# One block of rows for a layer's weights, loaded in six parts over six passes

**Trace summary.** One profiled execution on the slowest core, in us unless ns is written; L12 is line 12 of the kernel. 1 busy time (PEld: TensorE's weight loads), 2 busy tenths in 40 slices (PEclk: granted clock), 3 DMA queues, 4 the chain that ended last, 5 costly groups with the idle time before them and its releaser, 6 DMA issues.

```text
span 5229.9 us, 199479 instructions
## 1 busy us (share of the span) xinstructions
PE 4267.3 (82%) x63995; PEld 2892.6 (55%) x63995; DVE 4701.0 (90%) x18196; ACT 3681.0 (70%) x8186; POOL 2480.1 (47%) x3033
## 2 busy tenths in 40 slices
PE   6999999999999735555555555559999999999998
PEld 4666667666766413333333333336666666666666
DVE  6989889898989579999999999968989898989898
ACT  4666666666666548888888888846766666666666
POOL 4656555555555113333333333325556555555554
PEclk8999999999999855555555555569999999999999
DMA  4333433334333121111111111114333433343433
GB/s 126 91 106 89 109 101 88 105 96 116 87 105 96 47 56 46 46 46 46 46 43 44 45 46 46 46 34 113 96 104 86 118 96 105 87 115 96 109 89 88
DMA packets 236535, 425.15 MB, mean 81 GB/s; under 512 B 66554, under 2 KB 89936, under 8 KB 234644
## 3 DMA queue, kind: packets, MB, share of 16 engines
q1 hardware_dynamic: 236436, 423.68, 30.0%
HBM read 313.20 MB, written 110.36 MB: 81 GB/s over the span
## 4 chain that ended last, share of the span: by engine, by line
DVE 27%; PE 26%; issue 6%; ACT 2%; DVEq 2%; POOL 1%; POOLq 0%; ACTq 0%
DVE arena L1119 16%; PE rings L541 8%; DVE arena L1126 6%; PE rings L552 3%; PE psM L619 3%; PE psX L572 3%; PE psX L602 2%; DVE arena L1010 2%; PE psM L645 2%; PE psM L654 1%; DVE arena L976 1%; DVE arena L1008 1%; PE rings L584 1%; DVEq L1118 1%; PE psX L565 1%
## 5 line engine op out<-in xcount | busy, mean ns | idle before, releaser
L892 ACT ACTIVATE arena<-arena 128x32 f32<-128x32 f32 x4096 | 1318.7, 322 | 262.2 <-DVE arena L1126 241.9
L431 POOL TENSOR_TENSOR arena<-arena 128x512 f32<-128x512 f32 x784 | 976.0, 1274 | 891.9 <-DVE arena L976 891.9
L976 DVE TENSOR_TENSOR arena<-rings,rope_tab 128x512 f32<-128x512 f32 x1600 | 992.7, 682 | 206.7 <-ACT arena L786 205.1
L541 PE MATMUL rings<-wqkv,arena 128*128 (+1 forms) x2400 | 1168.7, 610 | 10.4 <-ACT xres L765 7.2
L439 POOL TENSOR_TENSOR arena<-arena 128x1024 f32<-128x1024 f32 x392 | 738.2, 1904 | 592.6 <-DVE arena L949 592.3
L765 ACT ACTIVATE arena<-rings 128x512 f32<-128x512 f32 x815 | 447.4, 599 | 565.9 <-PE rings L552 463.2
L493 POOL TENSOR_TENSOR arena<-arena 128x128 f32<-128x128 f32 x1024 | 441.3, 431 | 646.7 <-ACT arena L892 636.8
L786 ACT ACTIVATE arena<-rings 128x512 f32<-128x512 f32 x800 | 478.0, 597 | 262.4 <-PE rings L541 250.3
L702 PE MATMUL rings<-arena 4*128 (+1 forms) x516 | 313.2, 708 | 393.4 <-DMA arena<-kq_dram 382.9
L541 PEld LDWEIGHTS rings<-wqkv,arena 128*128 128x128 f32 x2400 | 415.0, 191 | 333.7 <-issue 303.8
L702 PE MATMUL psM<-arena 4*128 (+1 forms) x516 | 312.4, 707 | 301.9 <-DVE arena L1126 301.9
(11 more groups left out here) (130 smaller groups left out, 7516.3 us busy)
## 6 DMA issues: line engine op xcount, KB each, us to landing
arena<-v_dram SPq DMA_DIRECT2D x784, 256.0 KB, 4.8
v_dram<-v_al SPq DMA_DIRECT2D x200, 512.0 KB, 2.9
arena<-kq_dram SPq DMA_DIRECT2D x516, 128.0 KB, 2.5
wqkv<-in_ffn_Wqkv SPq DMA_DIRECT2D x13, 1536.0 KB
wo<-in_ffn_Wo SPq DMA_DIRECT2D x52, 128.0 KB
w<-in_ffn_W SPq DMA_DIRECT2D x13, 341.0 KB
kq_dram<-arena SPq DMA_DIRECT2D x64, 64.0 KB, 2.0
arena<-kq_dram SPq DMA_DIRECT2D x129, 16.0 KB
```

The lines of the kernel that those rows point to most:

```text
L431: ins = pool.tensor_tensor(dst[:, :, a:a + h], dst[:, :, a:a + h], src[:, :, h - a:DH - a], ALU.add)
L541: pe.matmul(bank if name != "v" else bank.rearrange("p (k d) -> p k d", d=DH), xs[:, b, :], w, start=True, stop=True).then_inc(done[name, ...
L892: act.activation(hist[:, s, g, 0:RN], arg[:, g, :], ACT.Tanh, scale=betas[:, s // BLOCK, 0, s % BLOCK, g:g + 1]).then_inc(state, 1)
L976: ins = dv.tensor_tensor(dst[:, b, at:at + BANK].rearrange("p (h d) -> p h d", d=DH), src, tab, ALU.mult)
```

**Timings so far.**

| what | us |
|---|---|
| median of three runs | 5230.49 |
| the profiled execution, its own time | 5231.83 |
| span of the profile | 5229.9 |
| TensorE busy | 4267.3 (82%) |
| VectorE busy | 4701.0 (90%) |
| first pass of each layer, phase 0 | 41.20, 36.83, 40.51, 36.83, 41.03, 36.01 |
| first pass of each layer, phase 1 | 38.07, 38.85, 38.17, 39.17, 37.66, 37.81 |
| last pass ahead of the third and the fifth layer | 37.09, 37.14 and 37.07, 37.22 |
| any other pass of even layers, of odd layers | 33.86, 34.07 |

**Reference program.**

```python
def _L0_ffn_ref(x, Wqkv, q_scale, k_scale, Wo, ln_g, ln_b, W1, b1, W2, b2):
    for i in range(6):
        x = attn_layer(shift_tokens(x), Wqkv[i], q_scale[i], k_scale[i], Wo[i]) + x
        x = ffn_layer(shift_tokens(x), ln_g[i], ln_b[i], W1[i], b1[i], W2[i], b2[i]) + x
    return x

x = L0_attn_x
x = x + 0.5 * _L0_ffn_ref(_layernorm(x), ...)     # FFN stack, phase 0
x = x + _L0_attn_ref(_layernorm(x), ...)          # recurrence
x = x + 0.5 * _L0_ffn_ref(_layernorm(x), ...)     # FFN stack, phase 1
```

**Modification.** On the host, all weights and vectors of a layer are put side by side into one block of 128 rows and 5,298 columns. In SBUF one tile holds it, and the former tiles become views of that tile. A layer is loaded by six transfers of 883 columns each. One is requested at the head of each of the first six passes of the layer ahead; the last two passes have none. The wait for the end of the previous layer stays ahead of the first. At the start of the kernel all six are requested together. Cut to its core:

```diff
+WIDTHS = {"wqkv": 3 * INNER, "wo": PAIRS * DIM, "w1": 2 * FF, "w2": len(FF_CUTS) * DIM, "cols": N_COLS, "scales": 2 * DH}
+AT = {name: sum(list(WIDTHS.values())[:n]) for n, name in enumerate(WIDTHS)}
+SIXTHS = 6
+SIXTH = -(-sum(WIDTHS.values()) // SIXTHS)
...
-        wqkv = sb("wqkv", [DIM, 2, 3 * INNER])
-        wo = sb("wo", [P, 2, PAIRS, DIM])
...
+        layer_w = sb("layer_w", [P, 2, SIXTHS * SIXTH])
+        wqkv, wo, w1, w2, cols, scales = (layer_w[:, :, AT[name]:AT[name] + n] for name, n in WIDTHS.items())
...
-        W_DMAS = 13
+        W_DMAS = SIXTHS
...
-            def load_layer(l, half):
...
+            def load_sixth(l, half, n):
+                at = bass.ds(n * SIXTH, SIXTH)
+                sp.dma_start(layer_w[:, bass.ds(half, 1), at], layer_in[bass.ds(l, 1), :, at].rearrange("l p n -> p l n")).then_inc(in_w, 16)
...
-            load_layer(0, 0)
+            for n in range(SIXTHS):
+                load_sixth(0, 0, n)
...
                     await_(sp, "down", 0, ph, l * POS - 1)
                     sp.wait_ge(in_w, loads_of(ph, l))
-                    load_layer((l + 1) % layers, (l + 1) % 2)
-                    with sp.Fori(0, POS) as p:
+                    sp.sem_inc(apart_sp, 1)
+                    with sp.Fori(0, SIXTHS) as p:
+                        load_sixth((l + 1) % layers, (l + 1) % 2, p)
+                        for name, b, ahead in SP_ORDER:
+                            steps[name](ph, l * POS + p + ahead, b)
+
+                    with sp.Fori(SIXTHS, POS) as p:
                         for name, b, ahead in SP_ORDER:
                             steps[name](ph, l * POS + p + ahead, b)
```

More of the change, by code:

```diff
@@ L92, with build @@
 ARENA = 26852
-def build(nc, x, tables, mask, ident_in, spread_in, cols_in, W_in, W_k, W_v, W_q, W_beta, b_beta, W_out,
-          Wqkv, q_scale, k_scale, Wo, W1, W2, b2, out, layers=LAYERS, phases=2):
+def build(nc, x, tables, mask, ident_in, spread_in, W_in, W_k, W_v, W_q, W_beta, b_beta, W_out,
+          layer_in, out, layers=LAYERS, phases=2):
     B, T, _ = x.shape
@@ L132, in build @@
         xmid = sb("xmid", [P, B, T + 1])
-        wqkv = sb("wqkv", [DIM, 2, 3 * INNER])
-        wo = sb("wo", [P, 2, PAIRS, DIM])
[L135 to L138, removed]
+        layer_w = sb("layer_w", [P, 2, SIXTHS * SIXTH])
+        wqkv, wo, w1, w2, cols, scales = (layer_w[:, :, AT[name]:AT[name] + n] for name, n in WIDTHS.items())
+        wo = wo.rearrange("p o (c n) -> p o c n", n=DIM)
+        w2 = w2.rearrange("p o (j n) -> p o j n", n=DIM)
+        scales = scales.rearrange("p o (t d) -> p o t d", d=DH)
         rope_base = sb("rope_base", [P, POS, 4, DH])
@@ L1234, in spread_matrix, with layer_blocks, put @@
     return np.repeat(np.eye(P // RN, dtype=np.float32), RN, axis=1)
-def ffn_columns(ln_g, ln_b, b1):
-    cols = np.zeros((ln_g.shape[0], P, N_COLS), np.float32)
-    cols[:, :, 0], cols[:, :, 1] = ln_g, ln_b
+def layer_blocks(w_qkv, w_o, w_1, w_2, b_2, ln_g, ln_b, b_1, q_scale, k_scale):
+    layers = w_qkv.shape[0]
+    block = np.zeros((layers, P, SIXTHS * SIXTH), np.float32)
+    def put(name, rows, z):
+        block[:, rows, AT[name]:AT[name] + z.shape[-1]] = z
+    put("wqkv", slice(0, P), w_qkv)
+    put("wo", slice(0, P), w_o.reshape(layers, PAIRS // 2, 2, 2, DH, DIM).transpose(0, 2, 4, 3, 1, 5).reshape(layers, P, PAIRS * DIM))
+    put("w1", slice(0, P), w_1)
+    at = AT["w2"]
+    for j, (a, z) in enumerate(FF_CUTS):
+        block[:, 0:z - a, at + j * DIM:at + (j + 1) * DIM] = w_2[:, a:z]
+    block[:, z - a, at + j * DIM:at + (j + 1) * DIM] = b_2
+    at = AT["cols"]
+    block[:, :, at], block[:, :, at + 1] = ln_g, ln_b
     for h in range(2):
         for j, (a, z) in enumerate(FF_CUTS):
-            cols[:, 0:z - a, 2 + 3 * h + j] = b1[:, h * FF + a:h * FF + z]
-    return cols
+            block[:, 0:z - a, at + 2 + 3 * h + j] = b_1[:, h * FF + a:h * FF + z]
+    put("scales", slice(0, P), np.concatenate([q_scale, k_scale], -1)[:, None, :])
+    return block
 def kernel(**inputs):
@@ L1251 @@
     arrays = {n: np.ascontiguousarray(inputs["L0_" + n]) for n in (
-        "attn_x", "attn_W_in", "attn_W_k", "attn_W_v", "attn_W_q", "attn_W_beta", "attn_b_beta", "attn_W_out",
-        "ffn_Wqkv", "ffn_q_scale", "ffn_k_scale", "ffn_Wo", "ffn_W1", "ffn_W2", "ffn_b2")}
+        "attn_x", "attn_W_in", "attn_W_k", "attn_W_v", "attn_W_q", "attn_W_beta", "attn_b_beta", "attn_W_out")}
     shape = arrays["attn_x"].shape
@@ L1258 @@
     arrays["spread_in"] = spread_matrix()
-    arrays["cols_in"] = ffn_columns(*(np.asarray(inputs["L0_ffn_" + n]) for n in ("ln_g", "ln_b", "b1")))
+    arrays["layer_in"] = layer_blocks(*(np.asarray(inputs["L0_ffn_" + n]) for n in (
+        "Wqkv", "Wo", "W1", "W2", "b2", "ln_g", "ln_b", "b1", "q_scale", "k_scale")))
     nc = bacc.Bacc("TRN2", target_bir_lowering=False, num_devices=1)
```

**After the run.** About level: a run takes 0.26% less time than it did.

The kernel after takes 5218.97 us (median of 16 runs, 5215.29 to 5220.87), the kernel before 5232.72 us on the same chips (16 runs, 5227.0 to 5237.39). The ratio is 0.9974, with a 95% interval of 0.9967 to 0.9982: a gain of 13.75 us between the medians. The profiled execution took 5215.29 us, one of the shortest of the kernel after, so its span of 5213.3 us lies 16.6 us under the span of before, a little more than the medians differ.

What follows compares the result with a forecast made beforehand. The prediction took TensorE to set the pace in the FFN stacks, with at most 54 us to win in the layers' first passes. It counted 20 us of that as gain: 5230 less 20 gives 5210 us, range 5190 to 5234 us.

Steps and rivals of the forecast that it cites:

- The first step: In the FFN stacks TensorE sets the pace; twelve first passes are 54 us longer than 34 us each, through unexplained idle time.
- The second step: In a layer's first pass, TensorE's idle time is late instructions, delayed behind 2.7 MB of weights requested in one go.
- The third step: Of the 54 us by which twelve first passes exceed 34 us each, about two fifths, 20 us, go with the weights.
- two waits called free of the weights: TensorE idle where DMA engines have little to do: 2.89 us before 645.25 (loop turn), 3.08 us before 676.34.
- The fourth step: Same bytes, but each pass has a sixth, 2.5 us of transfer instead of 15, far from transfers the pass waits for.
- The sign of being wrong: Spread loads disturb clean passes, 0.4 us in five further passes of twelve layers: 24 us, giving about 5254 us.

**Why the prediction was right in its direction, with too large a gain.**

The main cause, shown: the kernel gained 13.75 us because the weights no longer travel while TensorE waits for its instructions in the first pass of a layer. With the old thirteen transfers merely requested three passes later the ratio was 0.9976, like the 0.9974 of the change; with the six new transfers requested together in the first pass it was 1.0043; with no weights loaded after the second layer's, 0.9974.

- The first step: TensorE sets the pace, and the first pass of a layer is longer by idle time that no semaphore explains. Right as to where the gain is: in the twelve first passes, 462.1 us before and 444.3 us after, and in hardly any other. Not all of their excess is idle time, though; the clock has a part in it, as told below.
- The second step: the idle time is late instructions, delayed behind the weights. Borne out by the position of the burst in the runs above, and by the instruction queue: in the second layer its first block of 16 KB stood 12 to 13 us into the pass before and 10 to 11 us after, and the idle time of 1.52 us that ended at 381.84 us is gone. The profile does not name the engine that a block is for; that TensorE waited for these is read from the times: each of its 177 idle times of more than 0.5 us without a semaphore, in six profiles, ended 2.2 to 3.4 us after a packet of that queue started, and with the burst ahead of the fourth pass, which enters no new code, that pass took 34.06 us, as without one. The Trainium skill, in "Runtime: NRT & Kernel Launch", section "Instruction fetch mechanics", says that a sequencer fills its instruction memory in 16 KiB blocks over a DMA queue of its own, and that a taken branch to a block outside the current window of two makes the engine wait until it is fetched. The trace agrees on the blocks and on the waits, with 80 packets of 16 KB on that queue; the second pass, which runs the same code as the first, has none, though the first had five, so here more than two blocks stayed.
- The third step: not all of the 54 us will go, but two fifths, 20 us. This is the term that was mis-sized. The first passes lost 17.8 us, a third, and the medians 13.75 us. The kernel that loads no weights after the second layer's has 443.3 us in its first passes, so 18.8 us was the most to be had there. The 20 us were a guess at a share, with nothing in the trace behind the fraction, and that it came as near as it did is luck. One of the two waits called free of the weights was not wholly so: that of 2.89 us at the turn of the loop began at 642.36 us, and the first weights were requested at 642.84. It was as long without any (2.86 us).
- What the prediction left out: the granted clock, which moved the gain both ways. In the third layer TensorE idled less after the change (2.26 us instead of 3.08 before the same group), yet the pass grew from 40.51 to 41.68 us. After the turn of the loop, with 2.64 us idle, the clock was granted at its lower level. First the window of before, with 2.89 us idle ahead of it, then that of after; the third value from the end is the granted clock:

```profile
645.00:648.00 3.00, 2.75 (x13) 2.47 (x14) 1.40 (x4) 0.00 (x0) 3.00 (x3) 1.00 0.95 397
```

```profile
642.40:645.40 3.00, 2.92 (x7) 2.42 (x8) 1.47 (x4) 0.00 (x0) 3.00 (x3) 0.50 0.96 280
```

  At 0.50 (1.2 GHz) the 16 matmuls took 5.32 us instead of 3.69. In phase 1 the clock added to the gain. There the first pass of the fourth layer had TensorE idle for 2.47 us before, and the lower clock behind it; after the change TensorE was idle for 0.82 us at that place, and the clock stayed at its upper level. The whole pass, before and after (window, length, TensorE busy, granted clock, DMA share, GB/s):

```profile
4380.00:4419.17 39.17, 35.36 (x632) 0.96 0.66 177
```

```profile
4370.47:4406.64 36.17, 33.73 (x632) 1.00 0.50 133
```

  In the odd layers (layers counted from 0) this goes with the burst. In the four kernels that have it out of the first pass, all 24 first passes of odd layers show a granted clock of 1.00. With the burst there, two of six show less before the change, and five of six with the six large transfers. These six passes took 225.5 us before and 213.9 to 214.9 in the four kernels, so 10.6 of the 17.8 us are theirs. In the even layers, which follow the turn of the loop, it falls either way without a burst: the third and the fifth layer of phase 1 had 1.00 after the change, but 0.95 and 0.92 with all six parts ahead of the fourth pass. These two passes gave 5.7 of the 17.8 us, and whether that is the change's doing is not shown. Of the 17.8 us, 4.8 came in phase 0 and 13.1 in phase 1.
- The fourth step: each pass has a sixth, far from the transfers that the pass waits for. Right in effect, and not needed. The estimate of 2.5 us for a sixth was too short (4.1 us from request to landing), but the passes with a sixth still took 33.84 to 33.88 and 34.04 to 34.10 us. With all six parts together ahead of the fourth pass, whose code TensorE had already run, the fourth pass took 34.06 us, so spreading was not what helped; leaving the first pass was.
- The sign of being wrong, that the spread loads disturb clean passes, 24 us, did not appear. The seventh and eighth passes of even layers take 0.05 us more than before (33.91 instead of 33.86), but these two have no loads, and they take 33.91 to 33.92 us also where no weights are loaded after the second layer's.

**What to carry to other kernels.**

In this kernel a loop that hands over to another part of the program has to bring in its instructions by DMA in its first pass, and a prefetch of 2.7 MB that was issued just there cost up to 18.8 us in twelve such passes. Issue such a prefetch some passes later, when the loop's code is in place; here it could even go in one burst (ratio 0.9976). To size such a gain, leave the suspected transfers out altogether once: that run gives the ceiling, and what stays idle in it belongs to something else. Idle time put down to "issue" in the first pass of a loop, and in no other, is the sign to look for, together with the packets of the instruction queue 2 to 3 us ahead of its end.

**What was not expected of the hardware.**

- Six transfers of 441.5 KB requested together in the first pass cost more than thirteen of mixed size with about the same bytes: ratio 1.0043 against the thirteen. The likeliest reason, that they fill the queues within 3.15 us instead of 8.8 us and the instruction block comes 13 to 14 us into the pass instead of 12 to 13, was not isolated. It would have to explain, too, why only the odd layers got slower.
- Entering other code costs time even on idle DMA engines. With no weights moving, the first passes of the layers were 35.7 us longer in sum than the others. At the upper clock throughout it was 0.8 to 2.3 us each, in the six odd layers and two even ones; the other four, at 0.88 to 0.94 on average, were 3.8 to 7.2 us longer. The turns of the loop ahead of the third and fifth layers cost 3 us more each (36.7 to 37.1 us instead of 34.07).
- A full burst is free for TensorE where the code is in place: with the DMA engines full, at up to 423 GB/s, for the first 7 us of a pass, the pass took 34.06 us.
